# A graph transformer layer on 8 cores: probabilities transposed in place, context in 8 products per tile, heads' rows moved by transfers

## The chip, the cores and the metric

The kernel runs on the 8 cores of one Trainium2 chip. Each core works on its own 8 of the 64 graphs, with a copy of all weights, and the cores do not talk to one another. The metric is the device time of the slowest core in microseconds. A core has TensorE (PE, matrix products into PSUM), VectorE (DVE), ScalarE (ACT), GpSimd (POOL) and SyncE (SP), which here issues every DMA transfer.

## The reference

Per graph there are 128 nodes of width 384, 8 heads of 48 columns, a feed-forward width of 1536, and `adj` as a bias on the scores:

```
q, k, v = split_heads(x @ wq + bq), split_heads(x @ wk + bk), split_heads(x @ wv + bv)
scores = einsum('bhqd,bhkd->bhqk', q, k) * scaling + adj[:, None, :, :]
ctx = einsum('bhij,bhjd->bhid', softmax(scores), v)        # back to (graph, node, 384)
x1 = rmsnorm(x + ctx @ wo + bo, alpha1, gamma1)
x2 = rmsnorm(x1 + silu(x1 @ w1 + b1) @ w2 + b2, alpha2, gamma2)
out = layernorm(x + x2)
```

x, adj and all weights are float32.

## The kernel before, in words

A core's 8 graphs are 4 groups (g = 0 to 3) of 2 tiles (t = 0, 1); a tile is one graph, and "tile 3.1" is g = 3, t = 1. The large products are made from a high and a low part of each operand: `product` (L479) issues hi x hi, hi x lo and lo x hi for each piece of 128 rows. The weights are split so once, from a staging buffer into `w_hi` and `w_lo`, while the first groups run.

The steps of a group on TensorE, with what they cost in instructions: `qk` (6 steps, 9 products of 256 columns each), `v` (2 steps, one for each tile, 9 products of 384 columns), `scores` (a tile; 8 products of 128 columns, two heads side by side in the two row halves of the array), `probsT` (a tile; 8 transposes of 128 columns), `context` (a tile), `attention_out` (a tile; 9 products of 384 columns), `x1T` (a tile; 3 transposes), `up` (12 steps, 9 products of 256 columns) and `down` (12 parts, 6 for each tile, 6 products of 384 columns each).

Between `scores` and `attention_out` a tile goes through these steps of the other engines. VectorE adds `adj` into `probs` (L851, two halves of 4 heads) and takes the negative maxima (L859). ScalarE takes the exponentials in place, with their sums (L702). VectorE multiplies by the reciprocal sums (L873, L875). TensorE transposes, ScalarE copies heads' half 0 to `probsT` (L714) and VectorE half 1 (L868). `context_step` (L600) then multiplies with `v`. The context comes out transposed, 384 rows in 3 blocks of 128. Heads have 48 rows, and a product writes 64 rows (a half of the array's columns), so a head may lie across two 64-row parts: 12 products for a tile, some of which add to what another wrote. ScalarE then writes the high part `ctxT_hi` (L723), VectorE the low part `ctxT_lo` (L881), and `output_projection` waits for that.

`probs` and `probsT` have one buffer for all tiles, so a tile's adj add waits for the transposes of the tile before it, and a tile's copy of `probsT` for the context of the tile before it.

The last two of the 8 heads of q and k lie in 16-row pieces beside the other heads. SP moves them to `qkT_last` with two transfers for each group (`move_heads`, L416).

The order of every engine's steps is written out by hand in five strings (`SYNC_ORDER`, `TENSOR_ORDER`, `SCALAR_ORDER`, `VECTOR_ORDER`, `GPSIMD_ORDER`). An entry `context.3:1@6` is step context, group 3, number 1, in PSUM bank 6. Each engine runs its string from left to right; a step waits on semaphores, and everything behind it on that engine waits with it. A step on TensorE also waits until the bank's last user has been read.

Of the kernel before, what the change touches and what calls it, by code (L numbers as in the profile page):

```python
# [13 lines left out]
HEADS = 8  # L14
# [27 lines left out]
    probsT.1:1@6,4 attention_out.1:0@1 scores.2:0@5,7 up.0:0-4@2,5,7,2,6 scores.2:1@5,7 context.1:1@4 up.0:5-8@2,6,0,3
    probsT.2:0@2,6 up.0:9-11@4,0,5 attention_out.1:1@2 down.0:0@7 down.0:1-2 scores.3:0-1@3,4,6,0 context.2:0@1
    down.0:3-5 down.0:6@5 probsT.2:1@2,1 down.0:7-11 x1T.1:0-1@3,4 v.3:0-1@1,2 attention_out.2:0@7 up.1:0-2@3,4,5
    context.2:1@3 up.1:3@4 probsT.3:0@5,3 up.1:4-7@4,6,0,4 down.1:0@6 up.1:8-11@3,0,1,4 down.1:1 attention_out.2:1@5
    down.1:2-4 context.3:0@3 down.1:5 down.1:6@2 x1T.2:0-1@0,1 down.1:7-11 up.2:0-3@4,7,5,3 probsT.3:1@6,0
# [1087 lines left out]
```

## Time and profile before

| | |
|---|---|
| Median of 3 runs | 203.15 us (202.05 to 203.45) |
| Profiled execution | 203.05 us |
| Its span, slowest core (core 3) | 201.2 us |
| Spans of the 8 cores | 199.1 to 201.2 us |
| Mean granted TensorE clock of the cores | 0.988 to 0.996 |
| PE matmul, busy | 190.0 us, 1514 records |
| DVE / ACT / POOL, busy | 149.2 / 108.8 / 75.1 us |
| DMA | 16.39 MB, mean 81 GB/s |

The span runs from the first to the last instruction of the slowest core; the profiled execution's own time is 1.85 us longer. PE is the matmul row of the trace; matmuls overlap, so the sum of their durations is more than the time they take. The chain of waits is the work that ended last, followed back from the end; its pieces add up to the span.

### The profile page before, as it was taken

The page shows a single profiled execution, that of the slowest core. Times are in us where ns is not written, and L with a number is a line of the kernel's source. Part 1 is how long each engine was busy: PE and PEld are TensorE (multiplying, and loading weights), DVE is VectorE, ACT ScalarE, POOL GpSimd, SP SyncE. Part 2 cuts the span into 40 slices and gives each one's busy share as a digit, 9 for nine tenths or more (in the row PEclk, how much of TensorE's full clock was granted, in tenths as well). Part 3 has the DMA queues.
Part 4 walks back from the last instruction along what each step waited for, and adds up shares of the span by engine and source line. Part 5 has one row for each costly group of instructions (what it writes and reads, how often), then busy time and mean ns, then how long its engine had stood idle before and what let it go on. Part 6 is the DMA issues. An engine that isn't in the chain of part 4 may idle for free.

```text
span 201.2 us, 4078 instructions; the slowest of 8 cores (199.1 to 201.2 us)
## 1 busy us (share of the span) xinstructions
PE 190.0 (94%) x1514; PEld 184.4 (92%) x1514; DVE 149.2 (74%) x320; ACT 108.8 (54%) x319; POOL 75.1 (37%) x84
## 2 busy tenths in 40 slices
PE   7699999899999999999999999999999999999960
PEld 7599999799999999989999989999999999999950
DVE  1283779598997888788897787998777935758274
ACT  3263599565983885562466374655746440773020
POOL 2000002506302556212147542454597052572821
PEclk9999999999999999999999999999999999999998
DMA  5863996997620041000002010300501001004012
GB/s 94 251 204 54 251 311 157 267 298 264 146 81 0 0 75 50 22 5 0 3 2 58 22 42 0 117 3 0 158 3 39 0 3 41 0 0 117 3 39 78
DMA packets 8819, 16.39 MB, mean 81 GB/s; under 512 B 992, under 2 KB 6624, under 8 KB 8800
## 3 DMA queue, kind: packets, MB, share of 16 engines
q1 hardware_dynamic: 8800, 16.13, 28.3%
q8 instruction: 12, 0.20, 0.4%
q14 instruction: 7, 0.06, 0.1%
HBM read 13.77 MB, written 1.57 MB: 76 GB/s over the span
## 4 chain that ended last, share of the span: by engine, by line
PE 83%; DMA 7%; SPq 2%; DVE 2%; issue 2%; ACT 2%; POOL 1%; POOLq 0%; ACTq 0%; DVEq 0%
PE psum L479 67%; PE psum L600 6%; PE psum L586 4%; DMA xT<-xT_in 4%; DMA rows<-rows_in 3%; PE psum L576 3%; PE psum L528 2%; PE psum L624 1%; ACT qkT L696 1%; SPq L416 1%; DVE hT L914 1%; POOL hT_lo L1045 0%; POOLq L131 0%; DVE probs L851 0%; SPq L387 0%
## 5 line engine op out<-in xcount | busy, mean ns | idle before, releaser
L479 PE MATMUL psum<-x1T_hi,w_hi 128*128 128x256 f32 x162 | 46.2, 285 | 0.2 <-DVE v L834 0.2
L479 PE MATMUL psum<-x1T_lo,w_hi 128*128 128x256 f32 x162 | 45.2, 279 | 0.0
L479 PE MATMUL psum<-x1T_hi,w_lo 128*128 128x256 f32 x162 | 45.2, 279 | 0.0
L1045 POOL TENSOR_TENSOR hT_lo<-hT,hT_hi 128x256 fp32r<-128x256 f32 x36 | 28.1, 793 | 35.9 <-DVE hT_hi L922 35.9
L750 ACT ACTIVATE half_z<-psum,cols_scaled 128x256 f32<-128x256 f32 x48 | 22.6, 471 | 30.8 <-PE psum L479 18.9
L914 DVE SCALAR_TENSOR_TENSOR hT<-hT,half_z 128x256 f32<-128x256 f32 x48 | 25.8, 547 | 15.3 <-ACT hT L754 15.0
L479 PE MATMUL psum<-w_hi,hT_hi 128*128 128x384 f32 x96 | 32.9, 342 | 0.3 <-ACT half_z L750 0.3
L479 PE MATMUL psum<-w_hi,hT_lo 128*128 128x384 f32 x96 | 32.3, 336 | 0.0
L479 PE MATMUL psum<-w_lo,hT_hi 128*128 128x384 f32 x96 | 32.2, 336 | 0.0
L479 PEld LDWEIGHTS psum<-x1T_hi,w_hi 128*128 128x128 f32 x162 | 30.4, 188 | 1.1 <-DVE v L834 0.4
L702 ACT ACTIVATE probs<-probs,neg_max 128x128 f32<-128x128 f32 x64 | 24.9, 392 | 11.4 <-DVE neg_max L859 11.3
L479 PEld LDWEIGHTS psum<-x1T_hi,w_lo 128*128 128x128 f32 x162 | 30.4, 188 | 0.0
L479 PEld LDWEIGHTS psum<-x1T_lo,w_hi 128*128 128x128 f32 x162 | 30.4, 188 | 0.0
L1055 POOL TENSOR_TENSOR v<-v,minus_half 128x1 f32<-128x1 f32 x16 | 11.0, 694 | 26.8 <-ACT psum L765 16.6
L1011 POOL TENSOR_TENSOR w_lo<-stage,w_hi 128x384 fp32r<-128x384 f32 (+1 forms) x3 | 5.6, 1863 | 41.1 <-DVE w_hi L810 37.6
L754 ACT ACTIVATE hT<-half_z 128x256 f32<-128x256 f32 x48 | 20.1, 418 | 1.5
L479 PEld LDWEIGHTS psum<-w_hi,hT_hi 128*128 128x128 f32 x96 | 18.0, 188 | 0.8 <-ACT half_z L750 0.5
L479 PEld LDWEIGHTS psum<-w_lo,hT_hi 128*128 128x128 f32 x96 | 18.1, 188 | 0.0
L479 PEld LDWEIGHTS psum<-w_hi,hT_lo 128*128 128x128 f32 x96 | 18.0, 188 | 0.0
L851 DVE TENSOR_TENSOR probs<-psum,adj 128x512 f32<-128x512 f32 x16 | 10.3, 686 | 9.8 <-PE psum L576 4.9
L815 DVE TENSOR_TENSOR w_lo<-stage,w_hi 128x1536 fp32r<-128x1536 f32 (+2 forms) x12 | 13.6, 1156 | 3.4 <-ACT w_hi L772 3.4
L922 DVE CAST hT_hi<-hT 128x256 fp32r<-128x256 f32 x48 | 14.0, 321 | 1.3 <-PE psum L479 1.2
(106 smaller groups left out, 406.7 us busy)
## 6 DMA issues: line engine op xcount, KB each, us to landing
stage<-w_in SPq DMA_DIRECT2D x6, 768.0 KB, 8.2
stage<-watt_in SPq DMA_DIRECT2D x8, 192.0 KB, 6.1
x<-x_in SPq DMA_DIRECT2D x4, 384.0 KB, 4.7
x_gamma<-x_in SPq DMA_DIRECT2D x4, 384.0 KB, 3.4
out<-y SPq DMA_DIRECT2D x8, 192.0 KB, 1.9
xT<-xT_in SPq DMA_DIRECT2D x3, 384.0 KB, 5.2
rows<-rows_in SPq DMA_DIRECT2D x1, 960.0 KB, 12.6
stage<-watt_in SPq DMA_DIRECT2D x2, 384.0 KB, 7.1
```

What stands on the lines that cost most here:

```text
L479: done = nc.tensor.matmul(out, left[a](step), right[b](step), start=first and n == 0 and m == 0, stop=last and n == len(steps) - 1 and m == 2,
L586: done = nc.tensor.transpose(bank("probsT", g, t, half)[:, tokens(c)], probs[:, half * HALF + c, :], ident[:, :])
L600: done = nc.tensor.matmul(bank("context", g, t)[64 * part : 64 * (part + 1), tokens(c)], v_window(t, first + head, 64 * block - DH * head) ...
L702: done = nc.scalar.activation(probs[:, j, :], probs[:, j, :], ACT.Exp, bias=neg_max[:, j : j + 1], accum_out=exp_sum[:, j : j + 1])
L750: nc.scalar.activation(half_z[:, f % RING, :], bank("up", g, f)[:, 0:NT], ACT.Identity, bias=cols_scaled[:, KD + f : KD + f + 1], scale=0. ...
L754: nc.scalar.activation(hT[:, f % RING, :], half_z[:, f % RING, :], ACT.Tanh).then_inc(tanh_done.sem, 1)
L815: nc.vector.tensor_tensor(w_lo[:, unit, at], stage[:, unit % STAGES, at], plain(w_hi[:, unit, at]), ALU.subtract).then_inc(lo_done[name, k ...
L851: nc.vector.tensor_tensor(probs[:, heads, :], heads_of(bank("scores", g, t, half)), adj[:, t : t + 1, :].to_broadcast([P, HALF, P]), ALU.a ...
L914: nc.vector.scalar_tensor_tensor(hT[:, f % RING, :], hT[:, f % RING, :], 1.0, half_z[:, f % RING, :], ALU.add, ALU.mult).then_inc(hT_done. ...
L922: nc.vector.tensor_copy(hT_hi[:, f, :], hT[:, f % RING, :]).then_inc(hT_hi_done.sem, 1)
L1045: nc.gpsimd.tensor_tensor(hT_lo[:, f, :], hT[:, f % RING, :], plain(hT_hi[:, f, :]), ALU.subtract).then_inc(hT_lo_by_pool.sem, 1)
L1055: nc.gpsimd.tensor_tensor(rstd[:, norm, t : t + 1], mean_square[:, norm, t : t + 1], minus_half[:, :], ALU.pow).then_inc(rstd_done.sem, 1)
```

## The change

**Context in 8 products.** `v` now has 64 columns for each head, 48 used and 16 zero. `context_step` issues one product for each head, with no additions: heads 0 to 5 go to the blocks 0 to 2, each head at row 0 or 64 of its block, and heads 6 and 7 to a fourth block. Rows 48 to 63 and 112 to 127 of the blocks come out as zeros.

**Transfers.** `ctxT` holds the high and low parts of all 4 blocks. SP then copies the 48 rows of head 6 from block 3 into rows 48 to 63 of blocks 0 to 2, and those of head 7 into rows 112 to 127 (`move_context`, two transfers for each tile, 16 in all). `output_projection` waits for both. The rows of `wo` are put in the matching order on the host. ctxT's evacuations cover 4 blocks of 128 columns in place of 3.

**In place.** `probs` has a buffer for each of the 2 tiles of a group, and the transposed probabilities are copied back into it; `probsT` is gone. An adj add now waits for the context of the same tile in the group before. `maximum` and `exponentials` get a wait of their own for `neg_max` and `exp_sum`. Small statistics that lay in a corner of `v` have their own tiles.

**New orders.** All five strings are new. The diff, cut to its core (of the strings one line each):

```diff
 SYNC_ORDER = """
-    ident.0:0 adj.0:0 xT.1:0 heads.0:0-1 xT.2:0 wo.0:0 rows.0:0 w1.0:0 wo.0:2 w1.0:2 heads.1:0-1 wo.0:1 x1.0:0
+    adj.0:0 wo.0:0 xT.1:0 w1.0:2 heads.0:0-1 ident.0:0 rows.0:0 xT.2:0 w1.0:0 wo.0:1-2 adj.1:0 heads.1:0-1 w2.0:0
...
 TENSOR_ORDER = """
-    up.2:4-5@1,2 attention_out.3:0@4 up.2:6-7@7,5 context.3:1@6 up.2:8-9@3,1 attention_out.3:1@2 up.2:10@7 down.2:0@0
+    down.2:0@0 context.3:1@7 up.2:10-11@4,6 down.2:1-3 attention_out.3:1@1 down.2:4-5 down.2:6@3 down.2:7-9
...
-        v = sb("v", [P, TILES, HALF, V_PAIR])
-        probs = sb("probs", [P, HEADS, P])
-        probsT = sb("probsT", [P, HEADS, P])
-        ctxT_hi = sb("ctxT_hi", [P, KD, P], F32R)
-        ctxT_lo = sb("ctxT_lo", [P, KD, P], F32R)
+        v = sb("v", [P, TILES, HEADS, 64])
+        probs = sb("probs", [P, TILES, HEADS, P])
+        ctxT = sb("ctxT", [P, HALF, 2, P], F32R)
...
+            def move_context(g, n):
+
+                t, odd = divmod(n, 2)
+                half = 64 * odd
+                if odd == 0:
+                    sp.wait_ge(ctxT_lo_done.sem, ctxT_lo_done.at(g, t + 1))
+                sp.dma_start(
+                    plain(ctxT[half + DH : half + 64, 0:PAIRS, :, :]), plain(ctxT[half : half + DH, PAIRS, :, :])
+                ).then_inc(context_moved.sem, 16)
...
-                for first in (0, HALF):
-                    for block, head, start, stop in CONTEXT_PARTS:
-                        c, part = divmod(first // HALF * 3 + block, 2)
-                        done = nc.tensor.matmul(
-                            bank("context", g, t)[64 * part : 64 * (part + 1), tokens(c)],
-                            v_window(t, first + head, 64 * block - DH * head),
-                            probsT[:, (head % 2) * HALF + (first + head) // 2, :], start=start, stop=stop,
-                        )
+                for h in range(HEADS):
+                    c, odd = divmod(h, 2)
+                    done = nc.tensor.matmul(
+                        bank("context", g, t)[64 * odd : 64 * (odd + 1), tokens(c)],
+                        v[:, t, h, :], probs[:, t, odd * HALF + c, :], start=True, stop=True,
+                    )
...
-                pe.wait_ge(ctxT_lo_done.sem, ctxT_lo_done.at(g, t + 1))
+                pe.wait_ge(context_moved.sem, context_moved.at(g, 2 * 16 * (t + 1)))
...
+                if n > 3:
+                    act.wait_ge(inv_sum_done.sem, inv_sum_done.at(g, n // 2 - 1))
+                elif g > 0:
+                    act.wait_ge(inv_sum_done.sem, inv_sum_done.at(g - 1, n // 2 + TILES + 1))
...
-                if t > 0:
-                    act.wait_ge(ctx_done.sem, ctx_done.at(g, t))
-                elif g > 0:
-                    act.wait_ge(ctx_done.sem, ctx_done.at(g - 1, TILES))
-                nc.scalar.copy(probsT[:, 0:HALF, :], heads_of(bank("probsT", g, t, 0))).then_inc(pt_evacuated0.sem, 1)
+                nc.scalar.copy(probs[:, t, 0:HALF, :], heads_of(bank("probsT", g, t, 0))).then_inc(pt_evacuated0.sem, 1)
...
-                nc.scalar.copy(ctxT_hi[:, :, :], bank("context", g, t)[:, 0:D].rearrange("p (c n) -> p c n", c=KD)).then_inc(ctxT_hi_done.sem, 1)
+                nc.scalar.copy(ctxT[:, :, 0, :], heads_of(bank("context", g, t))).then_inc(ctxT_hi_done.sem, 1)
...
-                if t > 0:
-                    dve.wait_ge(pt_done.sem, pt_done.at(g, t))
-                elif g > 0:
-                    dve.wait_ge(pt_done.sem, pt_done.at(g - 1, TILES))
+                if g > 0:
+                    dve.wait_ge(ctx_done.sem, ctx_done.at(g - 1, t + 1))
...
             def maximum(g, n):
+                t = n // 2
+                if n > 1:
+                    dve.wait_ge(exp_done.sem, exp_done.at(g, n - 1))
+                elif g > 0:
+                    dve.wait_ge(exp_done.sem, exp_done.at(g - 1, n + TILES + 1))
```

Two places of the order show the rest. First SP, from the loads after the heads moves of group 1 (the first of them is x or w2), before:

```order
L400 DMA x<-x_in 128x2x384
L406 DMA x_gamma<-x_in 128x768
L392 DMA adj<-adj_in 128x256
L441 DMA stage<-w_in 128x4x384 x3
L387 DMA xT<-xT_in 128x768
L429 DMA rows<-rows_in 128x1920
L416 DMA qkT_last<-qkT 48x1x512
```

and SP in the same place after the change (128x4x384 is a w2 load, 128x1536 a w1 load, 768 KB each):

```order
L435 DMA stage<-w_in 128x4x384
L385 DMA x<-x_in 128x2x384
L435 DMA stage<-w_in 128x4x384
L411 DMA ctxT<-ctxT 16x3x256 x2
L429 DMA stage<-w_in 128x1536
L372 DMA xT<-xT_in 128x768
L435 DMA stage<-w_in 128x4x384
L411 DMA ctxT<-ctxT 16x3x256 x2
L423 DMA rows<-rows_in 128x1920
L391 DMA x_gamma<-x_in 128x768
```

The context moves of tiles 0.0 and 0.1 stand between the bulk loads, and the large `rows` load behind the second pair. Second TensorE, around the context step of tile 0.1, before (`v` products of group 1 on both sides):

```order
L479 MATMUL psum<-w_hi,x1T_lo 128x384
L600 MATMUL psum<-probsT,v 64x128 x12
L479 MATMUL psum<-w_hi,x1T_hi 128x384
L479 MATMUL psum<-w_lo,x1T_hi 128x384
L479 MATMUL psum<-w_hi,x1T_lo 128x384
```

and after, where it follows a `qk` step, and the transposes of tile 1.0 and attention_out of tile 0.0 come next:

```order
L473 MATMUL psum<-xT_hi,w_lo 128x256
L593 MATMUL psum<-probs,v 64x128 x8
L580 MATMUL psum<-ident,probs 128x128 x8
L473 MATMUL psum<-w_hi,ctxT 128x384
L473 MATMUL psum<-w_lo,ctxT 128x384
```

The context step has 8 products where it had 12, and other steps stand around it.

## Rows read from the trace of the kernel before

**Rows 1.** The page: busy time and slices of the span.

```profile
PE 190.0 (94%) x1514; PEld 184.4 (92%) x1514; DVE 149.2 (74%) x320; ACT 108.8 (54%) x319; POOL 75.1 (37%) x84
...
PEclk9999999999999999999999999999999999999998
```

**Rows 2.** The chain of waits, in order of time: start us, us, what.

```profile
17.27 0.61 SPq L416
...
39.67 0.79 issue
...
112.62 0.68 DVE probs L851
...
116.40 11.31 PE psum L479 x75
...
158.48 33.54 PE psum L479 x228
...
194.49 0.49 ACT y L760
```

**Rows 3.** The page: groups with PE's idle time before them.

```profile
L479 PE MATMUL psum<-x1T_hi,w_hi 128*128 128x256 f32 x162 | 46.2, 285 | 0.2 <-DVE v L834 0.2
...
L479 PE MATMUL psum<-w_hi,hT_hi 128*128 128x384 f32 x96 | 32.9, 342 | 0.3 <-ACT half_z L750 0.3
```

**Rows 4.** VectorE's timeline, 34 to 41 us: start us, us, what [idle before].

```profile
35.86 0.55 DVE L881 TENSOR_TENSOR ctxT_lo<-psum,ctxT_hi 128x384 fp32r<-128x384 f32 x1
38.48 1.29 DVE L851 TENSOR_TENSOR probs<-psum,adj 128x512 f32<-128x512 f32 x2 [2.06 <-DMA adj<-adj_in]
39.68 0.68 DVE L868 COPY probsT<-psum 128x512 f32<-128x512 f32 x1
```

**Rows 5.** The chain of waits, a scores step and a context step.

```profile
70.07 1.09 PE psum L576 x16
71.16 1.51 PE psum L600 x24
```

**Rows 6.** The chain of waits: qk or v steps, transposes, down parts.

```profile
42.02 3.32 PE psum L479 x18
...
58.88 2.16 PE psum L479 x18
61.04 0.87 PE psum L586 x8
...
94.59 5.20 PE psum L479 x30
```

**Rows 7.** Groups of ScalarE and VectorE that read PSUM, 512 or 384 columns.

```profile
L868 DVE COPY probsT<-psum 128x512 f32<-128x512 f32 x8 | 5.4, 681 | 0.0
...
L714 ACT COPY probsT<-psum 128x512 f32<-128x512 f32 x8 | 4.6, 578 | 2.5 <-PE psum L586 2.5
...
L881 DVE TENSOR_TENSOR ctxT_lo<-psum,ctxT_hi 128x384 fp32r<-128x384 f32 x8 | 4.4, 551 | 0.8 <-ACT ctxT_hi L723 0.8
```

**Rows 8.** Transfers within the core, one w1 load: time on SP, time to landing.

```profile
L416 SPq DMA_DIRECT2D qkT_last<-qkT x1: 593/593/593, 50.6 to 50.6; - x1
DMA to landing us min/median/max: 2.6/2.6/2.6
...
L416 SPq DMA_DIRECT2D qkT_last<-qkT x1: 579/579/579, 52.3 to 52.3; - x1
DMA to landing us min/median/max: 5.5/5.5/5.5
...
L435 SPq DMA_DIRECT2D stage<-w_in x1: 570/570/570, 51.2 to 51.2; - x1
DMA to landing us min/median/max: 6.0/6.0/6.0
...
27.80 1.20 SPq L416 DMA_DIRECT2D qkT_last<-qkT  x2
```

**Rows 9.** Busy time by stretch: PE, PEld, DVE, ACT, POOL; clock, DMA.

```profile
20.00:60.00 40.00, 39.05 (x356) 37.08 (x355) 34.66 (x60) 29.75 (x97) 8.95 (x6) 1.00 0.75 224
```

More of the change, by code:

```diff
@@ L37 @@
+    x1.1:0 adj.3:0 heads.3:0-1 ctx.1:2-3 ctx.2:0-1 x1.2:0 out.0:0 ctx.2:2-3 ctx.3:0-1 x_gamma2.1:0 out.0:1 x1.3:0
+    x_gamma2.2:0 ctx.3:2-3 out.1:0-1 out.2:0 x_gamma2.3:0 out.2:1 out.3:0-1
 """
 TENSOR_ORDER = """
-    v.0:0-1@0,1 qk.1:0@2 scores.0:0-1@3,4,5,6 qk.1:1-5@7,2,3,4,0 probsT.0:0@7,2 qk.2:0-3@3,4,0,5 context.0:0@6
-    scores.1:0-1@7,1,2,3 probsT.0:1@4,0 qk.2:4@6 v.1:0@4 context.0:1@7 v.1:1@1 v.2:0@0 probsT.1:0@5,4
-    attention_out.0:0@1 qk.2:5@2 v.2:1@3 attention_out.0:1@4 context.1:0@6 qk.3:0-3@7,5,2,1 x1T.0:0-1@4,7 qk.3:4-5@5,2
@@ L42 @@
[L42 to L46, printed above, removed]
@@ L47 @@
-    up.2:4-5@1,2 attention_out.3:0@4 up.2:6-7@7,5 context.3:1@6 up.2:8-9@3,1 attention_out.3:1@2 up.2:10@7 down.2:0@0
-    down.2:1 up.2:11@5 x1T.3:0-1@6,3 down.2:2-4 up.3:0-1@4,2 down.2:5 down.2:6@1 down.2:7-11
-    up.3:2-11@7,5,6,3,4,2,0,7,5,6 down.3:0@1 down.3:1-5 down.3:6@3 down.3:7-11
+    v.0:0-1@0,1 qk.1:0@2 scores.0:0-1@3,4,5,6 qk.1:1-5@7,2,3,4,5 probsT.0:0@0,6 v.1:0@1 context.0:0@7
+    scores.1:0-1@2,3,4,5 qk.2:0-3@0,6,2,3 probsT.0:1@0,7 qk.2:4-5@6,2 context.0:1@7 probsT.1:0@0,3 attention_out.0:0@6
@@ new lines @@
+    v.1:1@4 v.2:0-1@5,1 context.1:0@3 attention_out.0:1@7 qk.3:0-4@4,0,2,6,7 x1T.0:0-1@4,0 scores.2:0@2,6 qk.3:5@7
+    up.0:0-2@4,0,2 probsT.1:1@6,4 up.0:3-5@0,7,3 context.1:1@2 scores.2:1@4,6 attention_out.1:0@0 up.0:6-9@7,3,4,6
+    down.0:0@2 v.3:0@5 probsT.2:0@1,7 attention_out.1:1@3 up.0:10-11@1,7 scores.3:0-1@4,6,1,0 context.2:0@3 down.0:1-4
+    x1T.1:0@7 down.0:5 down.0:6@4 down.0:7 x1T.1:1@3 down.0:8-11 up.1:0-2@6,2,7 probsT.2:1@3,4 up.1:3-4@6,2
+    attention_out.2:0@7 context.2:1@3 up.1:5@4 v.3:1@6 up.1:6-8@2,4,1 probsT.3:0@3,2 up.1:9-11@0,5,6
@@ L614, in output_projection @@
                     bank("attention_out", g, t)[:, 0:D],
-                    [lambda k, a=a: a[:, k, :] for a in (ctxT_hi, ctxT_lo)],
+                    [lambda k, part=part: ctxT[:, k, part, :] for part in range(2)],
                     [lambda k, w=w: w[:, k, 3 * D : 4 * D] for w in (w_hi, w_lo)],
@@ L881, in context_lo @@
                 nc.vector.tensor_tensor(
[L882 to L883 removed]
+                    ctxT[:, :, 1, :], heads_of(bank("context", g, t)), plain(ctxT[:, :, 0, :]), ALU.subtract,
                 ).then_inc(ctxT_lo_done.sem, 1)
```

142 lines of the change are left out of this document (67 added, 75 removed).

## The prediction, made before the changed kernel was run

> **What bounds the kernel now.** I read the page's busy shares and slices first. TensorE (PE) is busy for 190.0 of 201.2 us and has nine tenths or more of its clock in all slices but the last, VectorE for 149.2, ScalarE for 108.8 [rows 1]. Busy matmuls overlap, so the chain of waits, read second, must show whether PE is the limit. It does: from 26 us on it stands on PE except for two places, and from 158.48 us one piece of it has 33.54 us [rows 2]. What precedes PE's stretch (the first loads) and what follows it (the last normalisation, 194.49 us to the end) is not edited in a way that moves it. So the time changes by what PE no longer does and by how long PE waits.
>
> PE's waits are few: 0.2 us for the first v bias rows and 0.3 us for a half_z [rows 3], and 0.79 us before the second context step [rows 2]. The timelines give their reasons. At 25 us VectorE waits for the `rows` load. Before 38.48 us it waits 2.06 us for `adj`, and the copy of the second half of the transposed probabilities stands behind that add, until 40.36 us [rows 4]; PE's wait before context, which needs that copy, ends at 40.46 (39.67 + 0.79). At 112 us an adj add comes after transposes, since `probs` has one buffer, and VectorE's, GpSimd's and ScalarE's steps up to PE's wait at 116.40 follow it [rows 2]. Together 1.3 us.
>
> **The parts.**
>
> *Context products.* Before, a tile takes 12 products of 64 columns, after it 8; each leaves two records, so 24 become 16. A context step is 1.51 us in the chain [rows 5]. The nearest thing to the new step is a scores step: 8 products, 16 records, in half-arrays too, 1.09 us [rows 5]. From the difference, 0.42 us for 4 products; if all of the 1.51 us went with the number of products, it would be 0.50. I take 0.109 us for a product, the pitch at which 8 transposes take 0.87 us [rows 6]: 4 x 0.109 x 8 tiles = 3.5 us, all on the path. The ends are 8 x 0.42 = 3.4 and 8 x 0.50 = 4.0.
>
> *Change of array shape.* Each context step still begins and ends with a change between full and half array. The rest of the 1.51 us beyond 12 x 0.109 = 1.31 is 0.2 us at the borders, and it stays. The Trainium skill ("TensorEngine Tiling (Array Packing)", Key Properties) says that changing tiling mode drains TensorE. By that rule nothing is saved at the borders, and if the borders were all that a context step costs, the sum would lose its 3.5 us; the rows put only 0.2 of 1.51 us there.
>
> *Evacuations.* ctxT's high and low halves grow from 384 to 512 columns. A 512-column step from PSUM takes 578 ns on ScalarE and 681 on VectorE, where VectorE's 384-column one takes 551 [rows 7]. That is 8 x 0.13 us on VectorE and, taken the same, on ScalarE, beside PE's work: zero on the path, while both have the slack of rows 1. If that cover were gone it would be 2.1 us.
>
> *The transfers.* 16 transfers of 48 KB are new, two for each tile, and attention_out waits for them instead of ctxT_lo. The nearest rows are the same kind of move, qkT_last: 2.6 us from issue to landing, with 0.59 us of SP's time each [rows 8]. After a context step comes: ScalarE 0.58, VectorE 0.68, SP's first issue 0.6, then 2.6 for the second transfer, and about 0.2 of handoffs: 4.7 us. Without transfers it was 1.1 us. The cover is what the new TensorE order places between a context step and its attention_out. I price it with 1.08 us for a qk or up step (18 records, 2.16 us), 1.66 for a v or attention_out, 1.04 for a down part (five in 5.20 us), 0.9 for transposes and 1.1 for a scores or context step [rows 5, 6]. For tiles 0.0 to 3.1 it is 11.5, 8.6, 19, 10.7, 18, 10.1, 16 and 5.3 us. Only the last is thin: two up and three down steps against 4.7 us. So the transfers cost nothing if SP issues them at once and nothing lies ahead on the queue; else they cost the lateness beyond the cover. Behind the waiting SP stand the next weight, x, rows and heads loads: `rows` (960 KB) now follows ctx.0:2-3, and scale_x1 needs it.
>
> *In place, one probs buffer for each tile.* An adj add no longer waits for the transposes of the tile before but for the context of the group before. It takes away what set off the 0.3 us wait at 116 us. exp and max get new waits for VectorE's reciprocal and ScalarE's exp; the new orders put those earlier on VectorE, so zero, unless VectorE is late: then at most one such step, 0.68 us by VectorE's 512-column row [rows 7], each time.
>
> *New orders.* `adj` of group 1 now goes out ahead of the x and w2 loads, so the 0.79 us wait goes. `rows` goes out before xT.2, with `wo` already sent, so the 0.2 us wait goes. In exchange a 768 KB w1 load is issued ahead of the first heads move. The second half of that move was issued at 17.27 us [rows 2] and at 2.6 us landed at about 19.9, in the middle of PE's first scores. Behind such a load (and a small adj) a move took 5.5 us in place of 2.6 [rows 8], so this may cost 0 to 2.9 us; much of the load will have passed by 16.5 us, and I expect some 0.5 us. In the new TensorE order the attention_out of tile 1.0 and the transposes of tile 1.1 stand behind the first up steps, so these come 2.5 us earlier besides the shorter context steps and waits, and every weight has to be split by then; that and other places of VectorE at 0.87 busy (34.66 of 40 us up to 60 us, [rows 9]) may cost waits that the trace can't show. From below they cost nothing; from above I set the 3 us of one such collision. I take 1.3 us for all new waits, what the old orders had.
>
> **Sum.** 203.05 us is the profiled execution's own time, 0.1 below the median of the runs. 203.05 - 3.5 - 1.3 + 1.3 = 199.55, and 199.65 from the median: I say 199.6.
>
> **Rivals.**
>
> A, the forecast: PE stays the limit. 199.6; with no new wait 198.3, and 197.8 with the dearer price of products. With 1.4 us more waits, 201.0. Chance 0.64.
>
> B, covers too thin: the first heads move waits out the load ahead of it (+2.9 instead of 0.5), the last attention_out waits for its transfers by half a us. 199.6 + 2.4 + 0.5 = 202.5, and 201.0 where half of it comes. For it speaks the 5.5 us row [rows 8]; against it that the load is issued some 4 us before the move. Chance 0.17.
>
> C, slower: the small moves queue behind bulk loads. ctx.0:0-1 is issued behind two w2 loads and x1. If these are still all ahead, it lands later by 2 x 2.9 + 1.5 (x1 has 384 KB, half of a w2 load) = 7.3 us [rows 8]; the cover of tile 0.0 is 11.5 - 4.7 = 6.8 us, so 0.5 us of wait there. ctx.0:2-3 stands behind w1, xT and w2 (2.9 + 1.5 + 2.9 = 7.3) with only 8.6 - 4.7 = 3.9 us of cover: 3.4 us. `rows` and the split weights slip with them and hold up x1T and the first up, again by about one load, 2.9 us. 199.6 + 0.5 + 3.4 + 2.9 = 206.4 at worst, 203.0 at half. It decides once the loads ahead of a move reach 1.0 MB (3.9 us at 2.9 us for 768 KB). Against it: in the new order these loads come right after the heads moves of group 1, which end at 29.0 us [rows 8], 7 us before the first ctxT_lo, which starts at 35.86 us in this trace [rows 4]; a lone 768 KB load needs 6 us [rows 8]. The Trainium skill ("DMA: Bandwidth & Descriptors", Queues, rings and completion order) says that each DMA engine takes the descriptors of one issuer's ring in order. By it a move waits for all that SP issued before; the trace agrees, 5.5 us against 2.6. Chance 0.11.
>
> D, the change doesn't do what it says: a context step stays at 1.5 us, as loading weights or the change of shape sets it. 199.6 + 3.5 = 203.1. The 1.09 us of scores speaks against it. Chance 0.08.
>
> **Numbers.** The forecast is A's, 199.6. The range goes from 197.8 to 203.2: it leaves out C's greater part and a little below A. A difference of 1%, 2.0 us, is about what a measurement of this kernel can tell from none. Faster by over 1% (below 201.1): nearly all of A and a sixth of B and of the milder C: 0.68. Within 1%: most of B, D and a part of C, and the end of A: 0.24. Slower by over 1% (above 205.2): 0.08, C's worse half and unforeseen waits.
>
> **What would show it.** Context: 128 records, about 1.07 us a step in the chain. PE's idle time: no wait before attention_out, above all the last tile's and tile 0.1's; none at the first scores for qkT_last; none before the first up step. The transfers: about 2.6 us to landing, over 4 where the queue was full. The prediction fails if the chain names ctxT transfers, `rows` or VectorE between 20 and 60 us for more than 3 us in all, or if context steps stay at 1.5 us.

## The result, and the profile after

| | before | changed |
|---|---|---|
| Median of 6 runs | 203.43 us | 200.46 us (199.93 to 201.02) |
| Profiled execution | 203.05 us | 199.93 us |
| Span of the slowest core | 201.2 us (core 3) | 198.1 us (core 6) |
| Spans of the 8 cores | 199.1 to 201.2 us | 195.5 to 198.1 us |
| Mean granted clock of the cores | 0.988 to 0.996 | 0.989 to 0.996 |
| PE matmul, busy and records | 190.0 us, 1514 | 187.3 us, 1450 |
| DMA | 16.39 MB | 17.17 MB |

The ratio of the times is 0.987, 95% interval 0.984 to 0.990: the change takes 1.3%, 2.7 us by the ratio and 3.0 by the medians. The forecast was 199.6, 0.9 us lower than the median. One of the six runs before (225.82 us) was in a slower state, with a lower clock on some cores, and ratios here leave out such runs. The experiments ran in four sets on different chips, each with the kernel before beside it, so between sets the ratios are compared.

The page of the changed kernel, its busy shares, and two of its groups (out<-in, partitions x elements, count, then busy us, mean ns of one and the idle time before them):

```profile
PE 187.3 (95%) x1450; PEld 180.9 (91%) x1450; DVE 150.3 (76%) x320; ACT 108.9 (55%) x319; POOL 73.1 (37%) x84
...
L473 PE MATMUL psum<-w_hi,ctxT 128*128 128x384 f32 x48 | 14.1, 348 | 0.4 <-DMA ctxT<-ctxT 0.4
```

PE lost 64 records and 2.7 us of (overlapping) busy time, as 4 products less in each of 8 tiles leave it; VectorE gained 1.1 us over the 149.2 of [rows 1], ScalarE 0.1. What is new is the last line: attention_out now waits for a transfer. Pieces of the chain of waits of core 6, the slowest (start us, length us, what):

```profile
22.99 0.60 DVE probs L840
23.59 1.27 issue
24.86 0.56 DVE v L825
...
31.00 1.02 PE psum L593 x16
...
41.75 1.02 PE psum L593 x16
42.77 1.02 PE psum L580 x8
...
149.73 0.53 DVE hT L903
150.26 0.65 DVE ctxT L871
150.93 0.58 SPq L411
```

A context step is now 16 records in 1.02 us where it was 24 in 1.51 [rows 5]. That is 0.49 us for a tile, 3.9 us for 8. The 0.79 us wait before the second context step [rows 2] is gone too. Near the end of the chain stands something that wasn't there before: VectorE's low half of ctxT, SP's issue and then the transfer, with PE waiting for it. And in the first 30 us the chain goes through VectorE's steps and a gap of 1.27 us, where before PE was on it from 26 us. In that gap VectorE waits for `rows`: SP issued it at 19.22 us and it landed 5.6 us later, at 24.8, and the v step starts at 24.86.

To see where PE stands still, I took from each core's records the starts of successive matmuls, and summed what each distance has above the usual pitch of its kind, where that is over 0.165 us. In three stretches (from 12.5 to 30 us, 30 to 60, and after 60), in us:

| | core 0 | 1 | 2 | 3 | 4 | 5 | 6 | 7 | mean of all |
|---|---|---|---|---|---|---|---|---|---|
| before, to 30 | 0.9 | 0.4 | 0.9 | 0.5 | 0.4 | 0.7 | 0.9 | 1.1 | 0.7 |
| before, 30 to 60 | 1.0 | 0.3 | 1.6 | 0.9 | 0.4 | 1.5 | 1.0 | 0.5 | 0.9 |
| before, after 60 | 0 | 0 | 0 | 0.5 | 0 | 0 | 0 | 0 | 0.1 |
| changed, to 30 | 2.0 | 1.0 | 0.7 | 1.4 | 0.7 | 1.7 | 1.6 | 1.1 | 1.3 |
| changed, 30 to 60 | 0 | 0.2 | 1.2 | 1.2 | 0 | 0.2 | 0 | 0 | 0.4 |
| changed, after 60 | 0.3 | 0.8 | 0.4 | 0.5 | 0.8 | 0.6 | 0.6 | 0.7 | 0.6 |

So the old waits were 1.7 us on the mean core and the new ones are 2.2. 3.9 us of products less 0.5 us of additional waits is 3.4; the mean core's span fell by 2.9 us, that of the slowest by 3.1. Of the difference, 0.2 us is a later start of the first products (11.83 us after the span's start in place of 11.63 on the mean core); about 0.3 us stays unexplained. The loss sits at two places: the first 30 us, and one wait at 152 to 155 us on every core.

### The profile page after: what moved, and what is told of

Its sections match the earlier page's. It is cut to its first block, busy times and chain, and to the rows that moved or that the text cites. A ratio compares the mean times of both kernels' runs of the same rounds, so it can differ in the third digit from the quotient of the medians.

```text
span 198.1 us, 3992 instructions; the slowest of 8 cores (195.5 to 198.1 us)
## 1 busy us (share of the span) xinstructions
PE 187.3 (95%) x1450; PEld 180.9 (91%) x1450; DVE 150.3 (76%) x320; ACT 108.9 (55%) x319; POOL 73.1 (37%) x84
## 2 busy tenths in 40 slices
DMA packets 9843, 17.17 MB, mean 87 GB/s; under 512 B 1248, under 2 KB 7648, under 8 KB 9824
## 3 DMA queue, kind: packets, MB, share of 16 engines
HBM read 13.77 MB, written 1.57 MB: 77 GB/s over the span
## 4 chain that ended last, share of the span: by engine, by line
PE 74%; DMA 8%; DVE 5%; ACT 4%; SPq 3%; issue 2%; POOL 2%; POOLq 0%; ACTq 0%
PE psum L473 61%; DMA stage<-watt_in 4%; PE psum L593 4%; PE psum L580 3%; PE psum L570 3%; DMA rows<-rows_in 2%; DMA ctxT<-ctxT 2%; DVE hT L903 2%; PE psum L616 1%; ACT qkT L688 1%; ACT half_z L741 1%; ACT hT L745 1%; PE psum L522 1%; POOL hT_lo L1034 1%; DVE probs L865 1%
## 5 line engine op out<-in xcount | busy, mean ns | idle before, releaser
L473 PE MATMUL psum<-x1T_hi,w_hi 128*128 128x256 f32 x162 | 46.0, 284 | 0.0
L473 PE MATMUL psum<-x1T_hi,w_lo 128*128 128x256 f32 x162 | 45.2, 279 | 0.0
L473 PE MATMUL psum<-x1T_lo,w_hi 128*128 128x256 f32 x162 | 45.2, 279 | 0.0
L473 PE MATMUL psum<-w_hi,hT_hi 128*128 128x384 f32 x96 | 33.0, 344 | 0.0
L473 PE MATMUL psum<-w_hi,hT_lo 128*128 128x384 f32 x96 | 32.3, 336 | 0.0
L473 PE MATMUL psum<-w_lo,hT_hi 128*128 128x384 f32 x96 | 32.2, 336 | 0.0
L473 PEld LDWEIGHTS psum<-x1T_hi,w_hi 128*128 128x128 f32 x162 | 30.4, 188 | 0.7 <-issue 0.3
L473 PEld LDWEIGHTS psum<-x1T_hi,w_lo 128*128 128x128 f32 x162 | 30.4, 188 | 0.0
L473 PEld LDWEIGHTS psum<-x1T_lo,w_hi 128*128 128x128 f32 x162 | 30.4, 188 | 0.0
L903 DVE SCALAR_TENSOR_TENSOR hT<-hT,half_z 128x256 f32<-128x256 f32 x48 | 24.1, 511 | 7.6 <-ACT hT L745 7.5
L1044 POOL TENSOR_TENSOR rstd<-mean_square,minus_half 128x1 f32<-128x1 f32 x16 | 10.4, 656 | 36.9 <-ACT psum L756 20.1
L473 PEld LDWEIGHTS psum<-w_hi,hT_hi 128*128 128x128 f32 x96 | 18.0, 188 | 0.3 <-issue 0.3
L473 PEld LDWEIGHTS psum<-w_lo,hT_hi 128*128 128x128 f32 x96 | 18.1, 188 | 0.0
L473 PEld LDWEIGHTS psum<-w_hi,hT_lo 128*128 128x128 f32 x96 | 18.0, 188 | 0.0
L473 PE MATMUL psum<-w_hi,ctxT 128*128 128x384 f32 x48 | 14.1, 348 | 0.4 <-DMA ctxT<-ctxT 0.4
```

The lines of the kernel that those rows point to most:

```text
L473: done = nc.tensor.matmul(out, left[a](step), right[b](step), start=first and n == 0 and m == 0, stop=last and n == len(steps) - 1 and m == 2,
L903: nc.vector.scalar_tensor_tensor(hT[:, f % RING, :], hT[:, f % RING, :], 1.0, half_z[:, f % RING, :], ALU.add, ALU.mult).then_inc(hT_done. ...
L1044: nc.gpsimd.tensor_tensor(rstd[:, norm, t : t + 1], mean_square[:, norm, t : t + 1], minus_half[:, :], ALU.pow).then_inc(rstd_done.sem, 1)
```

## Why attention_out waited: tiles 0.1 and 3.1

**Tile 0.1.** The timeline of core 3 (start us, length us, engine line, what, in brackets the idle time before it and what ended it):

```profile
44.59 0.59 ACT L714 CAST ctxT<-psum 128x512 fp32r<-128x512 f32 x1 [3.25 <-PE psum L473]
...
45.32 0.68 DVE L857 COPY probs<-psum 128x512 f32<-128x512 f32 x1
...
45.92 0.68 DVE L871 TENSOR_TENSOR ctxT<-psum,ctxT 128x512 fp32r<-128x512 f32 x1
...
46.63 1.35 SPq L411 DMA_DIRECT2D ctxT<-ctxT  x2
...
50.84 0.44 PE L473 MATMUL psum<-w_hi,ctxT 128*128 128x384 f32 x1 [0.61 <-DMA ctxT<-ctxT]
```

The context step had ended at 41.3 us. ScalarE's high half started 3.3 us later, since ctxT has one buffer and attention_out of tile 0.0 (PE, L473, 42.66 to 44.5 us) was still to read it. Then VectorE's low half stood behind a copy of probabilities, and the second transfer landed 3.55 us after SP had issued it. From the context step's end to attention_out that makes 9.5 us, where the prediction had set 4.7 against a cover of 8.6.

**Tile 3.1.** The same view of core 3, ScalarE and VectorE:

```profile
148.64 0.47 ACT L741 ACTIVATE half_z<-psum,cols_scaled 128x256 f32<-128x256 f32 x1 [0.75 <-POOL hT_lo L1034]
149.14 0.42 ACT L745 ACTIVATE hT<-half_z 128x256 f32<-128x256 f32 x1
149.47 0.57 ACT L714 CAST ctxT<-psum 128x512 fp32r<-128x512 f32 x1
...
149.59 0.53 DVE L903 SCALAR_TENSOR_TENSOR hT<-hT,half_z 128x256 f32<-128x256 f32 x1 [0.36 <-ACT hT L745]
150.07 0.69 DVE L871 TENSOR_TENSOR ctxT<-psum,ctxT 128x512 fp32r<-128x512 f32 x1
...
150.79 1.21 SPq L411 DMA_DIRECT2D ctxT<-ctxT  x2
...
154.79 0.45 PE L473 MATMUL psum<-w_hi,ctxT 128*128 128x384 f32 x1 [0.31 <-DMA ctxT<-ctxT]
```

Both halves stand behind a silu step (half_z, hT) which waits for GpSimd's hT_lo, 0.75 us. And the second transfer took 3.3 us to land, where the first took 2.2. Across the cores the first half of this pair took 2.2 us, the second 3.1 to 3.6. What lay on the DMA engines meanwhile on core 3, from 151.8 to 154 us (packets, MB, share of 16 engines; then the issues, KB each, us to landing):

```profile
q1 hardware_dynamic: 264, 0.28, 38.7%
q8 instruction: 1, 0.02, 2.6%
...
out<-y SPq DMA_DIRECT2D x1, 192.0 KB, 3.2
ctxT<-ctxT SPq DMA_DIRECT2D x1, 48.0 KB, 3.3
```

Three things share this stretch: the transfer, a 192 KB store of the output that SP issued behind it, and one packet of the instruction queue, of 16,384 bytes. The engines are 39% busy on the mean of the stretch. The long packet runs on one DMA engine from 152.71 to 153.64 us (0.92 us). The transfer's data are 48 packets of 1,024 bytes, three for each of the 16 engines. 45 of them had run by 153.00 us; the last three run one after another from 153.62 to 153.96, when the long packet is over. So it is on all 8 cores: the last three packets of this transfer start where the long packet ends.

The Trainium skill ("DMA: Bandwidth & Descriptors", Queues, rings and completion order) says that each DMA engine drains a whole packet of one queue before it turns to another; the same page (Why a DMA increments its semaphore by 16 and not by 1) says that only the full count of 16 means that all data landed. By these rules one long packet on one of 16 engines delays a small transfer as a whole, and the trace agrees, with 3.3 us against 2.2.

The packet comes near this point of the program on every core (149.7 to 152.7 us). The ten traces of this code that have the transfers bear it out. 955 of the transfers start after 60 us. 75 of these took more than 2.5 us (up to 3.9), and each of the 75 shares its time with such a packet. The 747 that meet none of these packets took 2.3 us at most.

## The experiments

**The parts of the change.** First the changed kernel with 12 products again (4 heads are computed twice, with the same result):

```diff
-                for h in range(HEADS):
+                for h in (0, 1, 2, 3, *range(HEADS)):
```

> The changed kernel, with 12 context products in a tile in place of 8: those of heads 0 to 3 are issued twice, with the same result. It undoes the saving in products and nothing else. Theory (TensorE is the limit, and a half-array product costs 0.109 us wherever it stands): 8 tiles x 4 x 0.109 = 3.5 us more than the changed kernel's 200.46, so 203.9, and context steps of 1.45 to 1.5 us in the chain. Rival (a context step is set by its borders or by what surrounds it, and the gain came from the orders): under 1 us more, below 201.5.

Measured: 202.85 us, ratio to the kernel before 1.000 (0.997 to 1.003). Products are thus worth 2.4 us of the changed kernel's gain by the medians, 2.7 by the ratios. In its trace a context step is 1.46 us, so 0.44 for 4 products or 3.5 us in all. The whole kernel rose by less than that, since both waits before attention_out are gone: after 30 us PE waits 0.1 us on the mean core, where the changed kernel waits 0.9. At tile 3.1 the 8 steps' extra length moved the transfers away from the instruction queue's packet: the second one lands in 2.2 us on every core, in place of 3.1 to 3.6. Tile 3.1 on core 3, where no bracket stands before attention_out:

```profile
151.32 0.69 DVE L871 TENSOR_TENSOR ctxT<-psum,ctxT 128x512 fp32r<-128x512 f32 x1
152.04 1.21 SPq L411 DMA_DIRECT2D ctxT<-ctxT  x2
...
155.94 0.35 PE L473 MATMUL psum<-w_hi,ctxT 128*128 128x384 f32 x1
```

Second, the changed kernel without its 16 transfers, so that rows 48 to 63 and 112 to 127 of each block stay zero and heads 6 and 7 are left out of the result:

```diff
-                pe.wait_ge(context_moved.sem, context_moved.at(g, 2 * 16 * (t + 1)))
+                pe.wait_ge(ctxT_lo_done.sem, ctxT_lo_done.at(g, t + 1))
...
-                steps[name](g, n)
+                if name != "ctx":
+                    steps[name](g, n)
```

> The changed kernel without the 16 ctxT transfers; attention_out waits for ctxT_lo as before the change. This leaves out the rows of the last two heads (the output lacks them). Theory (the transfers cost only what the two waits show, 0.83 us before attention_out of tile 0.1 and 0.47 us before that of tile 3.1 on core 3): 0.8 to 1.3 us less, 199.2 to 199.7. Rival (the transfers also hold up SP and with it the loads behind them, so that they cost more than their waits): over 2 us less, below 198.5. Second rival (the cores with such waits are not the ones that end last, or other waits take their place): less than 0.3 us.

Measured: 200.27 us, ratio 0.985 (0.983 to 0.987). The waits after 60 us are zero on all cores, yet only 0.2 us came by the medians, 0.4 by the ratios, where the theory wanted 0.8 or more; the second rival comes nearest. The slowest core here (7) had 2.2 us of waits before 30 us and 0.5 up to 60. So the 16 transfers cost some 0.2 to 0.4 us, which is inside the error (the intervals overlap); the slowest core is set by the start, and the start varies from core to core.

Third, both edits at once, which leaves the orders and the buffers of the change alone, and still leaves out the rows of heads 6 and 7:

> Both together: 12 products in a tile and no transfers (the rows of the last two heads are left out). What is left of the change is the buffers, the wider evacuations and the new orders. Theory (parts add up, and the orders are worth next to nothing by themselves, since the three waits that they took away, 1.7 us on core 3, came back as start-up waits of about 1.2): 200.46 + 3.5 - 1.0 = 202.9, 0.5 below the kernel before. Rival (the orders carry the gain): below 201.5. Third (the old orders were better): above 203.6.

Measured: 203.08 us, ratio 1.000 (0.998 to 1.002). The buffers for each tile and the new orders give nothing by themselves. Against the second experiment the four products are worth 2.8 us by the medians, 3.0 by the ratios. The waits before 30 us grew to 1.5 us on the mean core, from 0.7. Those after 30 us, 1.0 before, are 0.4, all of it at 190 to 192 us on 6 cores (0.2 to 0.7 us each), where PE waits for VectorE's last split. The two nearly cancel, as the theory had it.

**The old orders.** The new code with the five strings of the kernel before, and the ctx entries put in where the low halves are ready (the first lines against the old string of SP, the last ones against the new one of TensorE):

```diff
-    ... w2.0:2 w2.0:1 w2.0:0 xT.3:0 rows.0:1 heads.2:0
+    ... w2.0:2 ctx.0:0-1 w2.0:1 w2.0:0 xT.3:0 rows.0:1 ctx.0:2-3 heads.2:0
...
-    down.2:0@0 context.3:1@7 up.2:10-11@4,6 down.2:1-3 attention_out.3:1@1
+    context.3:1@6 up.2:8-9@3,1 attention_out.3:1@2 up.2:10@7 down.2:0@0
```

> The changed code with the five order strings of the kernel before, into which only the ctx transfers are put, each as soon as SP can issue it. 8 products, in place. Theory: the waits for rows and adj come back (1.3 us), the start-up waits of the new order go (about 1.2), and the last attention_out has only two up steps, 2.2 us, to cover 4.7 to 5.9 us from its context step, so 2.5 to 3.7 us of wait in that one place: 200.46 + 0.1 + 3 - 0.5 = 203, with a wait of about 3 us before the last attention_out in the trace. Rival (old orders without that cover are harmless, since the transfer overlaps with other waits): 200.5 or less. Rival (many covers are too thin in the old order): above 205.

Measured: 210.07 us, ratio 1.033 (1.031 to 1.036), 6.8 us over the kernel before and 9.6 over the changed one. Waits by the same count: 3.1 to 5.6 us between 30 and 60 us and 2.8 to 3.7 after 60, on every core. The chain of core 6:

```profile
37.76 10.09 DMA stage<-w_in
47.85 0.02 issue
47.87 0.28 ACT w_hi L672
...
49.25 0.59 ACT ctxT L712
...
49.87 0.70 DVE ctxT L869
...
50.59 0.58 SPq L409
...
51.21 2.19 DMA ctxT<-ctxT
...
53.43 2.50 PE psum L471 x9
```

The transfer lands in 2.2 us, so its own queue is free. The train from ScalarE's high half at 49.25 to PE at 53.43 takes 4.2 us, and PE stands still for 2.7 of them. The chain also shows why the high half is late: the split of a w2 load stands ahead of it on ScalarE, and that load landed 10.1 us after its issue. The same train alone costs 2.8 us at the last tile, where only two up steps lie between context and attention_out. What the expectation calls the second rival, a time above 205, came.

The clock takes part too. On core 6 PE stood still for 2.7 us up to 53.43 and for 2.6 us up to 155.99, and about 1 us after each of these waits the granted clock fell from 1.00 to 0.50 (from the 2.4 to the 1.2 GHz level) for 3.4 us. On each of the other cores it fell once or twice, in or just after such a wait. The first stretch of core 6 (start:end, length, then busy us of PE, PEld, DVE, ACT and POOL, granted clock, DMA share, GB/s):

```profile
54.40:57.80 3.40, 3.40 (x23) 2.63 (x21) 1.83 (x2) 0.92 (x3) 0.54 (x1) 0.50 0.74 264
```

In the second one the 256-column products come every 0.21 us in place of 0.11. By that pitch such a stretch costs 1.6 us, an estimate, so some 3 us of core 6's time. In the changed kernel no core's clock falls before its last products are done.

So the new orders are what makes the transfers free: worth nothing alone, some 9 us with them, of which a part is the clock. The ctx entries could stand elsewhere in the old strings; this is one placement.

**The start.** The waits between 12.5 and 30 us in the changed kernel follow late loads: xT.1 now goes out behind `wo` and the like, and VectorE waits for `rows`. I issued xT.1 and rows.0 ahead of wo.0, the first heads move ahead of w1.2, and moved a weight split of VectorE behind its copy of the transposed probabilities:

```diff
-    adj.0:0 wo.0:0 xT.1:0 w1.0:2 heads.0:0-1 ident.0:0 rows.0:0 xT.2:0 w1.0:0 wo.0:1-2
+    adj.0:0 xT.1:0 rows.0:0 heads.0:0-1 ident.0:0 wo.0:0 xT.2:0 w1.0:2 w1.0:0 wo.0:1-2
...
-    w_hi.0:0 xT_split.1:0 add_adj.0:0-1
+    xT_split.1:0 add_adj.0:0-1
...
-    probsT.0:0 max.0:2-3 w_lo.0:5
+    probsT.0:0 w_hi.0:0 max.0:2-3 w_lo.0:5
```

> The changed kernel with another order of the first loads only: xT.1 and the first rows go out before wo.0, the first heads move before w1.2, and VectorE's w_hi.0:0 stands after the first copy of transposed probabilities. Theory (the waits of TensorE between 17 and 28 us, 1.2 us on core 3 and 1.8 on core 0, come from xT.1, qkT_last and rows landing late behind wo and w1): waits there fall by 1 us, 199.4, and xT.1 lands 3 to 4 us after issue in place of 4.9. Rival (all cores load at once and the same bytes arrive at the same rate, so a wait only moves): no change, 200.2 to 200.7.

Measured: 202.62 us, ratio 0.993 (0.990 to 0.997). The changed kernel's is 0.987 (0.984 to 0.990), so this order is no faster and probably slower. The waits from 17 to 27 us fell to 0.25 us and less on 7 cores (0.74 on core 2), and on 7 of 8 cores one of 1.7 to 2.3 us stood at 28 to 31 us instead. Timeline of core 6:

```profile
29.71 0.51 ACT L674 CAST w_hi<-stage 128x384 fp32r<-128x384 f32 x1 [2.35 <-DMA stage<-watt_in]
30.13 0.58 ACT L705 COPY probs<-psum 128x512 f32<-128x512 f32 x1
...
30.76 1.09 PE L593 MATMUL psum<-probs,v 128*64 128x128 f32 x16 [1.60 <-ACT probs L705]
```

ScalarE waited for a part of `wo` that now came behind two w1 loads, and the copy that context needs stood behind that. The slowest core of this trace, core 5, lost more than its wait of 2.3 us: 1.6 us after it the granted clock fell to 0.50, the 1.2 GHz level, and stayed there from 32.34 to 39.17 us. At 0.21 us for a 256-column product in place of 0.12 that is about 3 us, an estimate. The other cores' clocks stayed at 1.00 until the last products, core 0's with the same wait.

So the second version lets that load go out earlier:

```diff
-    adj.0:0 xT.1:0 rows.0:0 heads.0:0-1 ident.0:0 wo.0:0 xT.2:0 w1.0:2 w1.0:0 wo.0:1-2
+    adj.0:0 xT.1:0 rows.0:0 heads.0:0-1 ident.0:0 wo.0:0 xT.2:0 wo.0:1 w1.0:2 wo.0:2 w1.0:0
```

> The other first loads of e5_start, with wo.1 and then w1.2, wo.2 and w1.0 behind xT.2. In e5_start TensorE's waits from 17 to 27 us fell to 0.2, and one of 1.7 to 2.3 us at 28 us took their place, since wo.1 landed late behind two 768 KB loads and ScalarE's w_hi.0:1 stands ahead of the copy of transposed probabilities. Theory (that order of two loads is all of it): the wait at 28 us falls below 0.5 and the time is 199 to 199.9. Rival (the loads of the first 30 us are limited in bytes, and something else lands late): 200.3 or more, with a wait for another load.

Measured: 201.18 us, ratio 0.986 (0.981 to 0.992), no different from the changed kernel's, as the rival had it. The wait at 28 us is gone and another of 0.6 to 1.0 us stands at 31 us on 6 cores, behind group 1's heads move. The chain of core 4:

```profile
27.34 0.58 SPq L400
...
27.96 3.40 DMA qkT_last<-qkT
...
31.41 1.39 PE psum L570 x20
```

**The old wait for adj alone.** In the kernel before, the smallest edit that the change's SP order suggests:

```diff
-    wo.0:1 x1.0:0
-    x_gamma2.0:0 adj.1:0 w2.0:2
+    wo.0:1 adj.1:0
+    x1.0:0 x_gamma2.0:0 w2.0:2
```

> The kernel before, with one entry of its SP order moved: adj.1 is issued ahead of x1.0 and x_gamma2.0. Theory (the wait of 0.79 to 0.95 us before the second context step comes from adj landing behind 768 KB of x): that wait goes, 0.5 to 0.9 us below 203.3, and the gain of the new orders in this place is shown on the old code. Rival (w2 and x wait for their turn instead, and attention_out or the first up step waits later): no change.

Measured: 203.08 us, ratio 0.999 (0.996 to 1.003), so the rival held here too. The wait at 38 us (0.26 to 1.5 us on 5 cores) is gone on all of them. At 48 to 50 us 5 cores wait 0.5 to 1.9 us, where in the kernel before 4 cores waited 0.2 to 1.0: 0.6 us less on the mean core at the first place, 0.3 more at the second. Timeline of core 6:

```profile
46.14 1.48 ACT L682 CAST w_hi<-stage 128x1536 fp32r<-128x1536 f32 x1 [4.52 <-DMA stage<-w_in]
47.53 0.47 ACT L723 CAST ctxT_hi<-psum 128x384 fp32r<-128x384 f32 x1
48.03 0.56 DVE L881 TENSOR_TENSOR ctxT_lo<-psum,ctxT_hi 128x384 fp32r<-128x384 f32 x1 [1.88 <-ACT ctxT_hi L723]
...
48.64 0.45 PE L479 MATMUL psum<-w_hi,ctxT_hi 128*128 128x384 f32 x1 [0.32 <-DVE ctxT_lo L881]
```

The high half of the context stands in ScalarE's order behind the split of a w2 load, and that load landed 10.0 to 11.5 us after its issue on the 5 cores that wait. A removed wait of an engine that soon meets a load-bound step is given back there, here about half of it. This is the same lesson as the third experiment, in the other kernel.

**Cover for the transfers.** From here on, three small edits of the changed kernel's orders. First, context of 3.1 ahead of a down part, attention_out of 0.1 one qk step later, and its low half ahead of a copy:

```diff
-    down.2:0@0 context.3:1@7 up.2:10-11@4,6
+    context.3:1@7 down.2:0@0 up.2:10-11@4,6
...
-    attention_out.0:1@7 qk.3:0-4@4,0,2,6,7
+    qk.3:0@4 attention_out.0:1@7 qk.3:1-4@0,2,6,7
...
-    residual1.0:0 probsT.1:0 ctxT_lo.0:1 v.1:1
+    residual1.0:0 ctxT_lo.0:1 probsT.1:0 v.1:1
```

> The changed kernel with more cover in its two thin places and nothing else: context.3:1 stands before down.2:0 (1.04 us more), attention_out of tile 0.1 behind qk.3:0 (1.08 us more), and ctxT_lo of tile 0.1 ahead of a copy on VectorE (0.6 us). A second ctxT buffer does not fit into SBUF. Theory (attention_out of 3.1 waits 0.26 to 0.77 us on every core, since the second of its two transfers takes 3.3 to 3.6 us in place of 2.2; that of 0.1 waits on some cores, since its evacuation waits for attention_out of 0.0 to free ctxT): both waits go, the transfer still takes over 3 us, 0.5 to 1 us less, 199.5 to 200. Rival (as without transfers): 200.3 or more.

Measured: 201.38 us, ratio 0.990 (0.985 to 0.994). Every core waits 1.31 to 1.45 us at 49 to 51 us, since the qk step put in as cover needs VectorE's split of xT.3, which was not ready. Timeline of core 6:

```profile
49.18 0.96 DVE L796 TENSOR_TENSOR xT_lo<-xT,xT_hi 128x768 fp32r<-128x768 f32 x1
50.20 0.39 PE L473 MATMUL psum<-xT_hi,w_hi 128*128 128x256 f32 x1 [1.10 <-DVE xT_lo L796]
```

And the wait of tile 3.1 stayed at 0.25 to 1.06 us, although context came one down part (1.04 us) earlier: its halves didn't, as they stood behind the silu step that waits for GpSimd. So the time is not below the changed kernel's, as the rival had it. This edit together with the second start order:

> Both edits. Theory: they add up to 1 to 2 us, 198.6 to 199.6, under both kernels. Rival: no better than the better one.

Measured: 200.9 us, ratio 0.987 (0.982 to 0.992), with the same wait at 49 to 51 us.

The next version leaves the qk step where it was and takes both halves of 3.1 ahead of that silu step on ScalarE and VectorE:

```diff
-    down.2:0@0 context.3:1@7 up.2:10-11@4,6
+    context.3:1@7 down.2:0@0 up.2:10-11@4,6
...
-    silu.2:3-8 ctxT_hi.3:1
-    silu.2:9-11
+    silu.2:3-7 ctxT_hi.3:1
+    silu.2:8-11
...
-    hidden_hi.2:6-7 hidden.2:8 ctxT_lo.3:1 out.1:0
+    hidden_hi.2:6-7 ctxT_lo.3:1 hidden.2:8 out.1:0
...
-    residual1.0:0 probsT.1:0 ctxT_lo.0:1 v.1:1
+    residual1.0:0 ctxT_lo.0:1 probsT.1:0 v.1:1
```

> The changed kernel with context.3:1 ahead of down.2:0, and its evacuations ahead of silu.2:8 on ScalarE and of hidden.2:8 on VectorE; ctxT_lo of tile 0.1 ahead of the copy of transposed probabilities. In e10_cover TensorE's last wait stayed, since ctxT_lo of 3.1 comes 1.25 us after the context step even so: it stands behind a silu step that waits for GpSimd. Theory: now ctxT_lo of 3.1 starts about 1.2 us earlier and the wait before the last attention_out (0.26 to 0.77 us) goes, while its second transfer still takes over 3 us; that before attention_out of tile 0.1 falls by 0.6 us where it was. 0.5 us less than the changed kernel on the same chip. Rival (other waits take its place): no less.

and beside it, on the same chip, the changed kernel once more:

> The changed kernel once more, as it is, on the chip of the next two. Theory: 0.987 of the kernel before, as on the first day, 200.3 to 200.8 us. If it is above 0.990 here, part of what the runs of single edits lost is the chip's and not the edit's.

Measured: 199.80 us (ratio 0.981, 0.977 to 0.986) against 200.30 (0.985, 0.981 to 0.988). The time is 0.5 us lower, though the intervals overlap; the traces say more. The changed kernel's second trace has 0.3 to 0.7 us of waits after 60 us on every core and up to 0.8 between 30 and 60; this one has none after 30 us on any core. Timeline of its core 3:

```profile
148.18 0.42 ACT L745 ACTIVATE hT<-half_z 128x256 f32<-128x256 f32 x1
148.75 0.59 ACT L714 CAST ctxT<-psum 128x512 fp32r<-128x512 f32 x1
149.36 0.48 ACT L741 ACTIVATE half_z<-psum,cols_scaled 128x256 f32<-128x256 f32 x1
...
149.87 0.68 DVE L871 TENSOR_TENSOR ctxT<-psum,ctxT 128x512 fp32r<-128x512 f32 x1
```

ctxT's high half now precedes the half_z that had waited for GpSimd. PE reaches attention_out at 155.04 us without a bracket, 5.2 us after the low half began. And the second transfer landed in 2.2 us on every core. Its DMA row on core 3 and its stretch, 151.2 to 153.6 us:

```profile
q1 hardware_dynamic: 270, 0.29, 36.1%
...
out<-y SPq DMA_DIRECT2D x1, 192.0 KB, 2.4
ctxT<-ctxT SPq DMA_DIRECT2D x1, 48.0 KB, 2.2
```

No instruction packet is among them; on this core it began at 153.80 us, when the transfer had landed. The queue's share of the engines is about the same as in the changed kernel (36.1 against 38.7%), and the output's store stands behind the transfer here too, so neither is what made the difference.

Last, this edit with the second start order:

> e12_last and the first loads of e9_start2 together. Theory: the start gives 0.3 to 0.5 us on the slow cores and the last place 0.5 us: 199.3 to 200, the fastest version. Rival: not to be told from the changed kernel (within 0.3 us).

Measured: 199.81 us, ratio 0.981 (0.977 to 0.985), the same as without the start order: after 30 us, 6 cores still wait 0.6 to 0.8 us at 30 to 31 us for group 1's heads move, and one 1.7.

A second buffer for ctxT, which would take the wait of tile 0.1 for attention_out of tile 0.0 away, was planned in two versions, alone (expected 199.2 to 200.0 us) and with the other first loads (198.5 to 199). Neither has a time: the buffer doesn't fit in SBUF beside the rest, where 2,592 bytes of each partition were left for a tile of 3,072. What the one buffer costs is so read from the trace alone.

## Why the prediction came out as it did, by its steps

**Context products: right, sized low.** 0.109 us each gave 3.5 us; the chain gives 0.49 for a tile, 3.9 us, near the upper of the two ends (4.0). With 12 products in the new code the step is 1.46 us, so 0.44 is the 4 products (0.109 each, as taken) and the other 0.05 belongs to the plain form of the step. No run separates what of it did that.

**Change of array shape: right.** A step of 8 products is 1.02 us, 0.15 over 8 x 0.109. So the borders stayed about as dear as the 0.2 taken. The Trainium skill ("TensorEngine Tiling (Array Packing)", Key Properties) says that a change of tiling mode drains TensorE. The trace agrees with a cost at the borders, 0.15 us; most of what a context step costs goes with its products.

**Evacuations: right.** Each of ctxT's halves took 0.57 to 0.59 us on ScalarE and 0.68 to 0.69 on VectorE, as taken, and no wait of PE came from their length alone.

**The transfers: price near, cover wrong at two tiles.** The 2.6 us to landing was 2.2 in most cases, but 2.6 to 5.0 at tile 0.0 and up to 4.0 at tile 0.1, among the bulk loads. The step that failed is "a context step is followed by the 4.7 us train, against the cover between context and attention_out". For tile 0.1 the train starts only when attention_out of tile 0.0 has read ctxT, 3.3 us after the context step; for tile 3.1 it starts when the silu step ahead of the halves has got its PSUM data and GpSimd's hT_lo, and its second transfer takes 3.3 us. The prediction called 3.1 thin, rightly, but with 0.6 us to spare, and said that the transfers cost nothing; 0.1 waited 0.8 and 1.0 us on two cores, 0.4 to 0.8 on three in the second trace of the same kernel, and not on the others. Its covers also take 1.66 us for a v or attention_out step, which none of its rows shows; the chain after has 1.57 to 1.59. Half a us of rival B's second mechanism came, as 0.3 to 0.8 us on every core.

**In place: no gain from the buffers.** The 0.3 us wait at 116 us on core 3 is gone, but the third experiment shows nothing left over from buffers and orders together. No chain shown here names the new waits of the exponentials and maxima.

**New orders: the old waits went, the new ones were larger.** 1.3 us was taken for either; they are 1.7 and 2.2 us on the mean core. The half us for the first heads move and its neighbourhood was too low: up to 30 us PE waits 0.6 us more than before, by loads set behind others (xT.1 on core 3 landed 4.9 us after issue). The wait for `rows`, which the prediction let go, stayed and grew: on 4 cores VectorE waits 0.5 to 1.3 us for that load, and PE then 0.2 to 1.0 us before the transposes of tile 0.0.

**Sum.** 203.05 - 3.9 - 1.7 + 2.2 = 199.65 against the 199.93 of the profiled execution. The two misses (0.4 us on products, 0.5 on waits) nearly cancelled, and the sum of the prediction, 199.55, was so close partly by luck. The sum here mixes the mean core's waits with the time of the slowest core; on the mean core alone the parts give 3.4 us and the spans 2.9.

**Rivals.** B came in part: its second wait, and little of its first (the first heads move took 3.0 to 3.6 us to landing, and PE waited 0.2 to 0.4 us for it on 3 cores). C did not: ctx moves issued behind w2 loads landed in 2.6 to 5.0 us at tile 0.0, inside its cover of 11.5. D fell. The covers that B fears are what the old orders lack, at 210 us: there the train is as long as its steps, with the ctx queue free (2.2 us), and at tile 0.1 a late w2 load sets its start.

## What to carry to other kernels

Count a transfer's cover from the latest of three: the end of what makes its data, the release of its buffer, and the step that stands ahead of the evacuation on ScalarE's or VectorE's order. Where PE sets the end, products taken away pay at nearly their own pitch (2.4 to 3.0 us of the 3.5 to 3.9 that the steps shrank); waits taken away in a stretch that lives on late loads come back in part or whole at the next load-bound step, as three of these orders showed. One long wait of the busiest engine can cost more than itself, as the clock did after waits of 1.9 to 3.8 us. A transfer between two PE steps costs nothing only with orders made for it: the same code took 210 us with the old orders and 200.5 with its own.

## What the runs showed of the hardware

A packet of 16,384 bytes of the instruction queue holds one of the 16 DMA engines for 0.9 to 1.8 us, and up to 2.4 in the first 50 us; there are 12 in each core's span before and 11 after. A 48 KB transfer that was under way then landed in 3.1 to 3.6 us at the last tile, in place of 2.2, though the engines as a whole were less than half busy. That the one causes the other rests on the order of the packets on all 8 cores (the transfer's last three start where the long one ends), on 955 transfers of ten traces, and on the versions whose transfer came ahead of the packet or away from it; no run set out to move the packet alone.

TensorE's granted clock fell from the 2.4 to the 1.2 GHz level after single long waits of a busy engine. By the count of the table above, with the old orders it did so in or after waits of 2.8 to 3.8 us, on every core, for 3.4 us each time. With the first edited start it did so on one core after 2.3 us, for 6.8 us, and in the kernel before with adj moved on one core after 1.9 us, for 3.4 us. Other waits of 1.7 to 2.9 us in the same runs left the clock as it was, so these runs give no rule.
